# Second attention and ternary stage: VectorE and TensorE work in another order

**Profile.** The page is one execution under the profiler, slowest core; times in us unless marked ns, Lnnn a source line. Parts: engine busy times, 40 slices in busy tenths (PEclk is TensorE's granted clock), DMA queues, the critical chain, the costliest instruction groups (busy, mean ns, idle before and its releaser), DMA issues.

```text
span 2289.2 us, 37416 instructions
## 1 busy us (share of the span) xinstructions
PE 2131.8 (93%) x14662; PEld 1801.4 (79%) x14662; DVE 1457.2 (64%) x3056; ACT 867.6 (38%) x1412; POOL 550.5 (24%) x506
## 2 busy tenths in 40 slices
PE   6999899999976999958999999999899999789998
PEld 4777799999976888846878878788878888677777
DVE  4445577677746766564899999974655555674332
ACT  4332566666633443323333333333322222222221
POOL 0122545555423210011334434410000000540000
PEclk9999899999998999979999999999999999999999
DMA  4110677877844220012677767652311111220000
GB/s 167 47 47 1 226 272 258 272 267 264 274 165 176 78 78 27 2 48 80 226 251 260 258 227 261 231 207 91 88 35 29 34 34 37 83 79 19 19 19 19
DMA packets 81086, 300.76 MB, mean 131 GB/s; under 512 B 14800, under 2 KB 15312, under 8 KB 79632
## 3 DMA queue, kind: packets, MB, share of 16 engines
q0 software_dynamic: 41168, 177.70, 22.9%
q1 hardware_dynamic: 39744, 120.67, 15.5%
HBM read 271.48 MB, written 14.25 MB: 125 GB/s over the span
## 4 chain that ended last, share of the span: by engine, by line
PE 32%; DVE 16%; issue 3%; DMA 2%; SPq 1%; ACT 1%; POOL 0%; DVEq 0%; POOLq 0%; ACTq 0%
PE mem_bank L97 7%; PE mem_bank L98 6%; PE mem_bank L99 6%; PE mem_bank L2624 5%; PE mem_bank L2636 4%; DVE h L1861 2%; DVE mem_found L1843 2%; DVE mem_w L1759 2%; PE mem_bank L2417 1%; DVE mem_hid L1881 1%; DVE mem_hidT L1890 1%; SPq L2249 1%; DMA at_raw<-at_qT 1%; PE mem_bank L2403 1%; DVE ter_ln_stat L168 0%
## 5 line engine op out<-in xcount | busy, mean ns | idle before, releaser
L97 PE MATMUL tok_ps<-tok_xT,tok_w 128*128 128x256 f32 (+1 forms) x770 | 239.8, 311 | 1.9 <-DVE tok_xT L682 1.9
L98 PE MATMUL tok_ps<-tok_xT,tok_w 128*128 128x256 f32 (+1 forms) x770 | 235.3, 306 | 0.0
L99 PE MATMUL tok_ps<-tok_xT,tok_w 128*128 128x256 f32 (+1 forms) x770 | 235.2, 305 | 0.0
L97 PE MATMUL mem_bank<-mem_xT,mem_w 128*128 128x512 f32 x512 | 201.5, 394 | 0.0
L99 PE MATMUL mem_bank<-mem_xT,mem_w 128*128 128x512 f32 x512 | 199.6, 390 | 0.0
L98 PE MATMUL mem_bank<-mem_xT,mem_w 128*128 128x512 f32 x512 | 199.2, 389 | 0.0
L674 DVE TENSOR_TENSOR tok_w<-tok_landing,tok_w 128x1792 fp32r<-128x1792 f32 x65 | 131.4, 2026 | 95.3 <-ACT tok_w L590 95.3
L1648 POOL DMA_INDIRECT mem_found<-in_experts,mem_row x128 | 132.3, 1033 | 237.1 <-DVE h L1861 209.9
L2624 PE MATMUL mem_bank<-ter_xT,ter_w 128*128 128x512 f32 x704 | 163.9, 394 | 5.9 <-DVE ter_hid L2596 5.9
L2624 PEld LDWEIGHTS mem_bank<-ter_xT,ter_w 128*128 128x128 f32 x704 | 133.7, 190 | 35.5 <-issue 7.4
L97 PEld LDWEIGHTS tok_ps<-tok_xT,tok_w 128*128 128x128 f32 x770 | 147.2, 191 | 9.6 <-issue 2.3
(11 more groups left out here) (326 smaller groups left out, 5577.5 us busy)
## 6 DMA issues: line engine op xcount, KB each, us to landing
mem_raw<-in_w_mlp SPq DMA_DIRECT2D x64, 768.0 KB, 5.7
tok_x_in<-in_x SPq DMA_DIRECT2D x16, 640.0 KB, 5.6
ysort<-tok_ybuf SPq DMA_DIRECT2D x38, 256.0 KB, 6.0
at_sized<-in_w_ter SPq DMA_DIRECT2D x12, 704.0 KB, 4.7
ter_raw<-in_w_ter SPq DMA_DIRECT2D x33, 256.0 KB, 3.0
at_raw<-in_w_at SPq DMA_DIRECT2D x8, 1024.0 KB, 6.2
at_raw<-at_qT SPq DMA_DIRECT2D x128, 64.0 KB, 2.0
at_raw<-at_kT SPq DMA_DIRECT2D x64, 64.0 KB, 2.0
```

The costliest lines, as they stand in the source:

```text
L97: pe.matmul(out, left[0], right[0], start=start, stop=False)
L98: pe.matmul(out, left[0], right[1], start=False, stop=False)
L99: return pe.matmul(out, left[1], right[0], start=False, stop=stop)
```

**Timings so far.**

| what | value |
|---|---|
| median of 3 runs | 2297.76 us (2297.59 to 2301.52) |
| profiled execution | 2290.98 us, span 2289.2 us |
| TensorE busy over the span | 93% |
| VectorE busy over the span | 64% |
| mean granted clock of TensorE | 0.974 |
| TensorE waits for the output scaling, 1610 to 1700 us | 7.7 us in 3 waits, longest 5.9 |
| gap ahead of the output products of the last block | 2.2 us |

**Reference program.**

```python
h = _L0_tok_ref(x, ...)                      # routed token projection, 2048 tokens x 512
h = h + _L0_attn_ref(_layernorm(h), ...)
h = h + _L0_ffn_ref(_layernorm(h), ...)
h = h + _L1_attn_ref(_layernorm(h), ...)     # "second attention", the change begins here
h = h + _L1_ffn_ref(_layernorm(h), ...)      # "ternary stage"

# _L1_attn_ref, clips of 64 tokens
q = q * cos + _rotate_half(q) * sin          # rotary, the same for k
att = SOFTCAP * jnp.tanh((q @ k.T) * scale / SOFTCAP)
att = jax.nn.softmax(jnp.where(causal, att, -jnp.inf), axis=-1)
y = (att @ v) @ Wo

# _L1_ffn_ref, weights 512 x 1408
def _quantize(w):
    gamma = jnp.mean(jnp.abs(w))
    return jnp.clip(jnp.round(w / (gamma + EPS)), -1.0, 1.0)
x1, x2 = x @ _quantize(w1).T, x @ _quantize(w2).T
out = (jax.nn.sigmoid(x1) * x2) @ _quantize(w3).T
```

**Change tried.** In attention's VectorE loop a rotary piece comes after the scaling and the mask of its slot, not before them. In the ternary stage's early steps the normalisation moves from the third slot to the fourth, the five roundings go to other slots, and the transposes with their splits come two slots later. In the ternary stage statistics and normalisation of the next block are cut in four steps, after chunks 6 to 9. The output products of the first two tiles begin with chunks 0 to 9, each waiting only for its own chunk, and the four transposes of the next block stand between them. VectorE's low parts of the transposed block move with them.

```diff
         for n in range(N + 6):
             m = FIRST + n - 2
-            if n >= 2 and m < BLOCKS * FIRST and m % FIRST < ROPES:
-                rope(m)
             if 3 <= n < N + 3:
                 take_o(n - 3)
             if n < N:
                 masked(n)
+            if n >= 2 and m < BLOCKS * FIRST and m % FIRST < ROPES:
+                rope(m)
...
+    ROUND_AT = {4: (0, 1), 7: (2,), 8: (3,), 11: (4,)}
     EARLY = 5
+    NORM_AT = {6: (0, range(0, 2)), 7: (0, range(2, BT)), 8: (1, range(0, 2)), 9: (1, range(2, BT))}
...
     def early_dve(dve, n):
 
-        i = n - (att.slots - 13)
+        i, k = n - (att.slots - 13), n - (att.slots - 6)
         if i == 0:
             dve.wait_ge(att.h_added, BT)
             ln.dve_stats(dve, 0, 0, first=True)
-        if i == 2:
+        if i == 3:
             ln.dve_normalise(dve, 0, 0)
-        if i == 1 or 3 <= i < EARLY + 2:
-            round_chunk(dve, W1, 0 if i == 1 else i - 2)
-        if 5 <= i < 5 + DC:
-            ln.dve_low_chunk(dve, 0, i - 5)
+        if i in ROUND_AT:
+            for f in ROUND_AT[i]:
+                round_chunk(dve, W1, f)
+        if 0 <= k < DC:
+            ln.dve_low_chunk(dve, 0, k)
 
     def early_pe(pe, n):
 
-        i = n - (att.slots - 13)
-        if i == 5:
+        k = n - (att.slots - 6)
+        if k == 0:
             pe.wait_ge(att.in_taken, att.in_pieces)
-        if 5 <= i < 5 + DC:
-            ln.pe_turn_chunk(pe, 0, i - 5, first=True)
+        if 0 <= k < DC:
+            ln.pe_turn_chunk(pe, 0, k, first=True)
...
-                if f == (6 if b == 0 else 1) and b + 1 < NBLK:
-                    ln.dve_scale(dve, b + 1, b + 1)
-            if b + 1 < NBLK:
-                ln.dve_low(dve, b + 1)
+                if f in NORM_AT and b + 1 < NBLK:
+                    step, tiles = NORM_AT[f]
+                    if step == 0:
+                        ln.dve_stats(dve, b + 1, b + 1, tiles=tiles)
+                    else:
+                        ln.dve_normalise(dve, b + 1, b + 1, tiles=tiles)
             for t in range(BT):
+                if t < 2 and b + 1 < NBLK:
+                    ln.dve_low_chunk(dve, b + 1, 2 * t)
+                    ln.dve_low_chunk(dve, b + 1, 2 * t + 1)
                 dve.wait_ge(out_done, b * BT + t + 1)
...
-            if b + 1 < NBLK:
-                ln.pe_turn(pe, b + 1)
-            pe.wait_ge(w_ready[W3], FC)
-            pe.wait_ge(hid_ready, (b + 1) * FC)
-            for t in range(BT):
-                if b * BT + t >= 2:
-                    pe.wait_ge(h_ready, b * BT + t - 1)
-                for f in range(FC):
+            def give(t, chunks):
+                for f in chunks:
+                    pe.wait_ge(hid_ready, b * FC + f + 1)
+                    if b == 0 and t == 0:
+                        pe.wait_ge(w_ready[W3], f + 1)
+                    if f == 0 and b * BT + t >= 2:
+                        pe.wait_ge(h_ready, b * BT + t - 1)
                     for x in range(2):
                         ins = pe.matmul(out_ps[t % 2][:], hidT[f][:, x, t * P:(t + 1) * P], w[W3][:, f * D:(f + 1) * D],
                                         start=f == 0 and x == 0, stop=f == FC - 1 and x == 1)
-                ins.then_inc(out_done, 1)
+                if chunks.stop == FC:
+                    ins.then_inc(out_done, 1)
+
+            for t in range(2):
+                give(t, range(0, FC - 1))
+                if t == 0 and b + 1 < NBLK:
+                    ln.pe_turn_chunk(pe, b + 1, 0)
+                    ln.pe_turn_chunk(pe, b + 1, 1)
+            for t in range(2):
+                give(t, range(FC - 1, FC))
+                if t == 0 and b + 1 < NBLK:
+                    ln.pe_turn_chunk(pe, b + 1, 2)
+                    ln.pe_turn_chunk(pe, b + 1, 3)
+            for t in range(2, BT):
+                give(t, range(0, FC))
```

More of the change, by code:

```diff
@@ L159, in dve_scale, with dve_stats @@
         self.dve_normalise(dve, n, b)
-    def dve_stats(self, dve, n, b, first=False):
-        if not first:
+    def dve_stats(self, dve, n, b, first=False, tiles=range(BT)):
+        if not first and tiles.start == 0:
             dve.wait_ge(self.xn_ready, n * BT)
@@ L166, in dve_stats @@
             dve.wait_ge(self.turned, n * DC)
-        for t in range(BT):
+        for t in tiles:
             dve.bn_stats(self.stat[:, t, :], self.h[:, b * BT + t, :]).then_inc(self.stat_ready, 1)
+        if tiles.stop < BT:
+            return
         dve.wait_ge(self.stat_ready, n * BT + BT)
@@ L172, in dve_stats, with dve_normalise @@
             dve.bn_aggr(self.moment[:, t, :], self.stat[:, t, :]).then_inc(self.moment_ready, 1)
-    def dve_normalise(self, dve, n, b):
+    def dve_normalise(self, dve, n, b, tiles=range(BT)):
         dve.wait_ge(self.rstd_ready, n + 1)
-        for t in range(BT):
+        for t in tiles:
             dve.tensor_scalar(self.xn[:, t, :], self.h[:, b * BT + t, :], self.moment[:, t, 0:1], self.rstd[:, t:t + 1],
@@ L2506, in early_act @@
     def early_act(act, n):
-        i = n - (att.slots - 13)
-        if 5 <= i < 5 + DC:
-            ln.act_high_chunk(act, 0, i - 5)
+        k = n - (att.slots - 6)
+        if 0 <= k < DC:
+            ln.act_high_chunk(act, 0, k)
     def early_dve(dve, n):
-        i = n - (att.slots - 13)
+        i, k = n - (att.slots - 13), n - (att.slots - 6)
         if i == 0:
```

**Estimate beforehand.** TensorE was taken as nearly always busy, so its idle gaps, nearly all ending with VectorE, could be won: 7 + 7 + 6 + 3.5 + 2 = 25.5 us, less 3, gives 22.5 us, so 2275 us, range 2264 to 2287.

**After the run.** Change in run time: -1.3%.

The changed kernel takes 2268.96 us (median, 2266.34 to 2271.89); the kernel before takes 2297.84 us (2297.59 to 2301.52). The ratio is 0.9867, with a 95% interval of 0.9852 to 0.9882: 28.9 us less. That is clear of the noise, though less than 2%. The prediction said 2275 us, range 2264 to 2287.

What follows compares the result with a forecast made beforehand.

Steps and rivals of the forecast that it cites:

- The step on block 0: Ternary block 0: cutting the lump and filling time with output products of finished chunks saves 6 us, VectorE staying the limit.
- The step on the steady part of attention: Second attention, steady part: five TensorE waits for output scaling, 5.4 us, go with scaling and mask ahead of rotary pieces.
- the first eight slots: Attention's first block: 7.7 us of waits of the same form, but with late transfers too; 2 us counted as won.
- The tail of attention: Attention's last slots: spreading statistics, rounding and normalisation wins about 5 us, less time at dropped clock 2 us; together 7 us.
- Blocks 1 to 3: Ternary stage: output products between transposes win 3.5 us in blocks 1 and 2; block 3's 2.2 us gap goes, 2 us.
- The discount: Whole kernel: 3 us taken off the sum, as part of the removed waits comes back against VectorE in the same slots.
- The other side: Ternary block 0: later first-weight roundings delay loads, TensorE waits some 30 us with dropped clock: 2303 us; chance of slower 0.02.

**Why the prediction held, and which of its steps failed.**

The kernel became 28.9 us faster, 2297.84 to 2268.96 us. The prediction said 22.5 us, with the right mechanism for most of it (TensorE's gaps end with VectorE, whose queue has other work ahead). That the sum came so close is in part luck: one term of it, for attention's steady part, failed by 7.8 us, and the other terms were together 12.5 us too small.

**The main cause: the ternary stage's main part.** With it alone put back as before, the kernel took 2288.12 us, 19.2 us more, and each of its four blocks of 512 tokens was again as long as before to within 0.1 us (block 0: 74.15 us, before 74.05, changed kernel 62.64). Block 0 brings 11.4 us of it. Before, statistics and normalisation in one lump held back the hidden product for which TensorE waited 5.0 us, and the transposes waited another 2.3 us. Behind these gaps the granted clock was down, 0.93 on the mean of the block, where 1.00 is 2.4 GHz. Waits of 7.3 us and some 4 us of slower matrix work make up the difference.

**The step on block 0 was under-sized.** The prediction counted 6 us of the 11.4, since it held that VectorE stays the limit there; the waits alone were 7.3 us. In the changed kernel TensorE is busy for 62.45 of block 0's 62.64 us, though VectorE's busy time is the same (46.6 us before and after): it was not too slow, its work stood in the wrong places. The two halves of the edit need each other. Against the 74.15 us with both put back, the four steps alone saved 2.6 us of block 0 (71.51 us), since the normalisation then ended late and the transposes waited 3.8 us for it; the new order of transposes and output products alone saved 3.7 us (70.44 us), since the lump's wait of 5.0 us was still there; both together saved 11.5 us. Each half alone left a gap of 3.8 us or more and a mean clock of 0.95; with both the clock is 1.00.

The Trainium skill, in "TensorE: Matmul & The Clock Gate", section "HAM oscillation — how this bites in real kernels", describes a kernel in which the wait between two bursts of matmuls, there for a DMA, brings the clock down, so that each next burst starts slow. The trace agrees for the 5.0 us wait in block 0, here for VectorE: before, the clock was at half from 2055.3 to 2062.2 us, and 0.93 on the mean of the block; without the wait it was 1.00. The waits of 1.9 us in blocks 1 and 2 left it at 1.00 in the kernel before.

**The step on the steady part of attention failed.** (A slot is one step of attention's loop, for one group of heads.) The prediction counted 5 us for five waits of 1.1 us for the output scaling, which would go with scaling and mask ahead of the rotary pieces, and said that the piece had slots to spare. The waits went, the gain did not come: six blocks of eight slots take 293.2 us instead of 290.5. The rotary piece had slots to spare, but what now stands behind it in VectorE's queue had not. VectorE waits some 2.15 us for the exponential of a slot before it can run the mask. Before, the rotary piece ran ahead of that wait, and the low parts of the transposes (a subtraction for which TensorE's next transposes wait) came right behind the mask, as VectorE's timeline of before shows (start, duration, in us):

```profile
1718.28 0.42 DVE L2332 TENSOR_TENSOR at_raw<-at_raw,at_mask 128x256 f32<-128x256 f32 x1 [2.16 <-ACT at_raw L2278]
1718.62 0.68 DVE L2150 TENSOR_TENSOR at_xT<-mem_bank,at_xT 128x512 fp32r<-128x512 f32 x1
```

In the changed kernel the rotary piece of 2 us comes between the two, and the low part starts 2.28 us after the mask instead of 0.34:

```profile
1719.62 0.42 DVE L2334 TENSOR_TENSOR at_raw<-at_raw,at_mask 128x256 f32<-128x256 f32 x1 [2.15 <-ACT at_raw L2280]
1719.97 0.69 DVE L2315 TENSOR_TENSOR at_qT<-at_qT,at_cos 128x512 f32<-128x512 f32 x1
1720.57 0.68 DVE L2316 TENSOR_TENSOR at_raw<-at_raw,at_sin 128x512 f32<-128x512 f32 x1
1721.29 0.69 DVE L2318 TENSOR_TENSOR at_qT<-at_qT,at_raw 128x512 f32<-128x512 f32 x1
1721.90 0.68 DVE L2152 TENSOR_TENSOR at_xT<-mem_bank,at_xT 128x512 fp32r<-128x512 f32 x1
```

and TensorE's, for the same moment:

```profile
1722.64 0.66 PE L2175 MATMUL mem_bank<-ident,at_raw 128*128 128x128 f32 x4 [0.79 <-DVE at_xT L2152]
```

These transposes had waited 0.79 us for the last line of VectorE's. Two such waits in eight slots cost more than the one that went. The Trainium skill says in "PSUM — Partial Sum Buffer", section "Engine vs sequencer instructions": "ScalarE/VectorE/GpSimdE queues are strict FIFO." The timeline above agrees, the low part runs only after the piece ahead of it. With the low parts put ahead of the rotary piece as well, the block takes 47.41 us, the waits for them are gone and the kernel takes 2256.45 us, 12.5 us less than the changed one. The six blocks then take 283.55 us, 6.9 less than before: the price that the prediction had set on these waits was about right, and what it lacked was the low parts. With the rotary piece put back to the front the kernel took 2267.81 us, within the noise of the changed kernel's 2268.96. The prediction gave 7 us to this reordering, 5 in the steady part and 2 in the first eight slots; 4.0 came in the first eight, where 7.7 us of waits for the scaling became 2.4, and 2.8 were lost again in the others.

**The tail of attention held.** For the last slots, in which the first steps of the ternary stage run too, the prediction had 7 us; the traces differ by 8.2. With the early steps alone put back in their old slots the kernel took 2277.88 us, 8.9 us more; its tail was 55.7 instead of 45.8 us, with a clock of 0.82 instead of 1.00. The order of mask and rotary piece has no part in it: with that alone put back the tail took 44.9 us.

**Blocks 1 to 3 were right in kind, small in size.** Predicted 3.5 us for blocks 1 and 2 and 2 us for block 3, measured 6.0 and 3.4. The prediction took little more than the idle time ahead of the transposes and of the last output products. In block 3 the 2.2 us gap of before was followed by 3.4 us at half clock. In blocks 1 and 2, 0.6 and 0.9 us came from cutting the lump (blocks of 62.27 and 62.52 us with the lump alone put back, 61.63 and 61.64 without it). With the order of the output products as before and the four steps kept, block 3 took 69.12 us, so its 3.4 us belong to that order.

**The discount.** The prediction took 3 us off for removed waits that come back against VectorE. That is what happened in attention's steady part, but there it cost 7.8 us against the forecast (5 us forecast, 2.8 lost), and in the tail and in the ternary stage nearly nothing came back. Term by term, forecast and measured: first eight slots 2 and 4.0 us, steady part 5 and -2.8, tail 7 and 8.2, block 0 6 and 11.4, blocks 1 and 2 3.5 and 6.0, block 3 2 and 3.4, which is 25.5 less the discount of 3, and 30.2 us between the traces.

**The other side.** The prediction's strongest way to a slower kernel, that later roundings of the first weights starve ternary block 0, did not come true: with the early steps in their old or new slots, block 0 takes 62.2 or 62.6 us.

**What to carry to other kernels.**

VectorE served its queue in order here, so a piece that is moved back brings forward what stood between its old and its new place, and it can delay all that stands behind the new one. It does so when the engine has a wait between the two places (here 2.15 us for the exponential), since the piece then no longer runs ahead of that wait. For each edit list what stands behind the new place, and who waits for that. Cut a lump on a helper engine only together with the order of its consumer, since a gap that only moves still costs itself and the clock behind it. Price a gap of TensorE of several us with the slower work after it and not by its own length alone: the two waits in block 0, 7.3 us, cost 11.4.

**What the runs showed of the hardware.**

TensorE's clock also fell where no gap had been over 1.4 us. With the early steps in their old slots the tail had seven waits of at most 3.4 us, 11.8 us in all, and a mean clock of 0.82; the first drop, 10.2 us at half clock from 1982.65 us on, came when the tail's waits had been 0.5 and 1.1 us and a third, of 1.4 us, was under way. The kernel before had six of at most 3.8 us, 13.3 us in all, and 0.91; the changed kernel eight of at most 1.6 us, 7.8 us in all, and 1.00. So with gaps of nearly the same sum the cost in clock can be twice as large, and what it will be was not to be read from the trace of before. Equal gaps differ too: the 1.9 us wait for the first transposes of block 1 left the clock at 1.00 in the kernel before, and was followed by 3.4 us at half clock in the kernel with the four steps but the old order of transposes and output products.

Some of VectorE's instructions were longer while GpSimd rounded its weights. In the changed kernel's tail, with GpSimd busy for 9.70 of 10 us, one mask took 1.53 us and the next 0.43:

```profile
1991.46 1.53 DVE L2334 TENSOR_TENSOR at_raw<-at_raw,at_mask 128x256 f32<-128x256 f32 x1
...
1994.27 0.43 DVE L2334 TENSOR_TENSOR at_raw<-at_raw,at_mask 128x256 f32<-128x256 f32 x1
```

The Trainium skill, in "SBUF — State Buffer", section "SBUF: two separate sides", says that VectorE and GpSimd share a pair of ports as an exclusive lock, held for a whole instruction, and that a VectorE instruction with two inputs in SBUF needs it when GpSimd's reads SBUF. The 1.53 us fits that: GpSimd's instruction ran from 1991.44 to 1992.70, the mask, whose two inputs lie in SBUF, started 0.02 us after it and ended 0.29 us behind it. The scaling, which has one input in PSUM, shows no such length; from 1970 to 2060 us:

```profile
L2327 DVE TENSOR_TENSOR at_raw<-mem_bank,at_inv_sum 128x256 f32<-128x256 f32 x10 | 4.2, 424 | 0.3
L2334 DVE TENSOR_TENSOR at_raw<-at_raw,at_mask 128x256 f32<-128x256 f32 x7 | 4.1, 583 | 3.8 <-ACT at_raw L2280 3.7
```

But the mask of 0.43 us also started beside a GpSimd instruction (1992.70 to 1994.41) and was not longer, and no run here isolates the effect.
